# Two-part float32r scores on half the array's rows, with paired heads in two of four attentions

**Trace summary.** The page is one execution under the profiler, slowest core; times in us unless marked ns, Lnnn a source line. Parts: engine busy times, 40 slices in busy tenths (PEclk is TensorE's granted clock), DMA queues, the critical chain, the costliest instruction groups (busy, mean ns, idle before and its releaser), DMA issues. The chain is left out here.

```text
span 3891.2 us, 68356 instructions
## 1 busy us (share of the span) xinstructions
PE 3272.1 (84%) x18661; PEld 1421.2 (37%) x18662; DVE 2802.1 (72%) x9321; ACT 2370.3 (61%) x3825; POOL 209.2 (5%) x691
## 2 busy tenths in 40 slices
PE   6667588887787788849779999999976999999979
PEld 5455233333333333335432322222233333333346
DVE  3435799899999899942268888888865777777731
ACT  1322588788888788821127777777753666666631
POOL 0001000000000000010000000000010000000011
PEclk8657799899999889979979999999987999999989
DMA  4522200000000000000140000000004000000000
GB/s 136 164 74 66 74 9 16 9 9 9 17 9 9 9 9 16 2 33 0 44 138 17 17 17 17 17 17 9 17 1 130 16 16 15 15 15 15 15 1 22
DMA packets 85065, 120.38 MB, mean 31 GB/s; under 512 B 13072, under 2 KB 70426, under 8 KB 84253
## 3 DMA queue, kind: packets, MB, share of 16 engines
q1 hardware_dynamic: 79613, 111.25, 9.4%
q10 hardware_dynamic: 5152, 5.71, 0.5%
HBM read 66.70 MB, written 49.69 MB: 30 GB/s over the span
## 5 line engine op out<-in xcount | busy, mean ns | idle before, releaser
L919 DVE TENSOR_REDUCE part_max<-ps 128x1 f32<-128x1024 f32 (+1 forms) x1024 | 1085.8, 1101 | 217.5 <-PE ps L788 208.6
L887 ACT ACTIVATE work<-ps 128x512 f32<-128x512 f32 (+1 forms) x1856 | 1046.8, 595 | 314.9 <-PE ps L804 268.5
L804 PE MATMUL ps<-q_stack,k_stack 99*128 99x512 bf16 (+1 forms) x1856 | 662.1, 388 | 45.6 <-ACT work L887 30.6
L788 PE MATMUL ps<-k_stack,q_stack 97*128 97x512 bf16 (+1 forms) x2048 | 559.6, 366 | 51.5 <-DMA k_stack<-k_rows 44.2
L1244 ACT ACTIVATE work<-ps 128x512 f32<-128x512 f32 (+1 forms) x832 | 465.5, 601 | 185.7 <-PE ps L1142 184.9
L817 PE MATMUL ps<-work,v_head 128*32 128x512 f32 (+1 forms) x3712 | 536.3, 608 | 0.0
L1139 PE MATMUL ps<-q_stack,k_stack 99*128 99x512 bf16 (+1 forms) x832 | 341.9, 411 | 136.9 <-ACT work L1244 120.1
L1304 DVE MAX8 cand<-hT 128x8 f32<-128x80 f32 (+1 forms) x2560 | 419.7, 227 | 33.8 <-ACT hT L1228 33.0
L1304 DVE MAX8 cand<-scratch 128x8 f32<-128x80 f32 (+1 forms) x2560 | 410.6, 227 | 43.6 <-ACT scratch L1228 34.9
L804 PEld LDWEIGHTS ps<-q_stack,k_stack 99*128 99x128 bf16 (+1 forms) x1856 | 154.7, 97 | 696.8 <-ACT work L887 602.1
L1118 PE MATMUL ps<-k_stack,q_stack 97*128 97x512 bf16 (+1 forms) x1024 | 240.7, 362 | 132.9 <-ACT scratch L1228 55.9
(11 more groups left out here) (181 smaller groups left out, 3234.7 us busy)
## 6 DMA issues: line engine op xcount, KB each, us to landing
q_stack<-q_rows SPq DMA_DIRECT2D x64, 384.0 KB, 3.7
q_rows<-work SPq DMA_DIRECT2D x32, 384.0 KB, 2.5
k_stack<-k_rows SPq DMA_DIRECT2D x32, 384.0 KB, 4.4
k_rows<-work SPq DMA_DIRECT2D x28, 384.0 KB, 2.5
k_stack<-k_rows SPq DMA_DIRECT2D x32, 300.2 KB, 4.1
q_rows<-work SPq DMA_DIRECT2D x32, 256.0 KB, 2.9
k_rows<-work SPq DMA_DIRECT2D x28, 256.0 KB, 2.9
q_stack<-max_T SPq DMA_DIRECT2D x384, 1.0 KB
```

The lines of the kernel that those rows point to most:

```text
L788: last = nc.tensor.matmul(ps[:, bank + (k0 - lo) // 512, 0:w], q_stack[0:A_ROWS, e, q:q + P], k_stack[0:A_ROWS, e, k0:k0 + w], start=True, ...
L804: nc.tensor.matmul(out, k_stack[0:B_ROWS, e, u * P:u * P + w], q_stack[0:B_ROWS, e, c * QC:(c + 1) * QC], start=True, stop=True).then_inc( ...
L887: act.activation(probs[0:w, slot_of(e, c, u), :], ps[0:w, bank_of(e, c, u), :], ACT.Exp).then_inc(p_ok, 1)
L919: nc.vector.reduce_max(part_max[:, c % 2, a:a + 1], s, axis=AX.X).then_inc(a_read, 1)
```

**Timings so far.**

- time, median of 3 runs: 3888.73 us (3883.98 to 3913.4)
- profiled execution: time / span: 3892.69 / 3891.2 us
- TensorE busy: 3272.1 us, 84%
- TensorE weight loads: 1421.2 us, 37%
- VectorE busy: 2802.1 us, 72%
- ScalarE busy: 2370.3 us, 61%
- GpSimd busy: 209.2 us, 5%
- mean granted TensorE clock: 0.906

**Reference program.**

```python
# block 0: h = _self_attn(...) in windows of 128, then
scores = jnp.einsum('bqhd,bkhd->bhqk', q, k) / jnp.sqrt(jnp.float32(D))
top_s, top_i = jax.lax.top_k(scores, TOPK)          # TOPK = 16
attn = jax.nn.softmax(top_s, axis=-1)
...
# block 1: self attention over 2048 tokens
attn = jnp.einsum('bnhd,bmhd->bhnm', q, k) * SCALE
attn = jax.nn.softmax(attn, axis=-1)
sa = jnp.einsum('bhnm,bmhd->bnhd', attn, v).reshape(Bx, Nx, C)
...
attn_c = jnp.einsum('bnhd,bshd->bhns', qc, kc) * SCALE
attn_c = jnp.where(context_mask[:, None, None, :], -jnp.inf, attn_c)
attn_c = jax.nn.softmax(attn_c, axis=-1)
```

**Change tried.** The parts of q and k become float32 values of 12 significant bits, two in place of three, split on VectorE by multiplying with 2^12 + 1. Three products (high x high, high x low, low x high) stand on 3 x 16 = 48 rows, and are multiplied as float32r. Heads with an even number have partitions 0 to 63 of the stacks, heads with an odd number 64 to 127, and each score matmul names its half of the array's rows in `tile_position`. Self and masked attention go through two heads at once in the order of `UNIT_AT`, so that the unit whose `stage_a` is run ahead is of the other head, on the other half, than the unit whose `stage_b` is run; `stage_a` is spread in single matmuls over the `stage_b` blocks. The split of the maxima and the last multiplication move from VectorE to GpSimd there. `q_stack` has one slot for each half and is loaded in two pieces of 1024 queries, `k_stack` has two slots for each half. Window and top-k attention keep their order. Semaphores are released and cleared after each attention. The diff, cut to its core:

```diff
@@ -43,9 +44,11 @@
 SCALE = 0.25
 EPS = 1e-6
 GROW = 32
-STACK = 6 * D
-Q_ROWS = ((0, 3, 0), (3, 2, 1), (5, 1, 2))
-K_ROWS = ((0, 3, 0), (3, 2, 0), (5, 1, 0))
+SPLIT = 2.0 ** 12 + 1.0
+STACK = 3 * D
+Q_ROWS = ((0, 0, 2), (2, 0, 1))
+K_ROWS = ((0, 0, 1), (1, 0, 2))
+TILE_ROWS = 64
 MASK_ROW = STACK
 MAX_ROW = STACK + 1
 A_ROWS = STACK + 1
...
         v_head = sb("v_head", [P, 2, NT, GROW])
-        q_stack = sb("q_stack", [P, 2, TOK], BF16)
-        k_stack = sb("k_stack", [P, 2, TOK], BF16)
+        q_stack = sb("q_stack", [P, TOK])
+        k_stack = sb("k_stack", [P, 2, TOK])
+        q_round = q_stack[:, :].bitcast(F32R)
+        k_round = k_stack[:, :, :].bitcast(F32R)
         work = sb("work", [P, PT_SLOTS * QC])
         o_acc = sb("o_acc", [P, 2, QC])
...
+                            nc.vector.scalar_tensor_tensor(up, x, SPLIT, x, ALU.mult, ALU.subtract).then_inc(step, 1)
+                            wait(dve, put[s], 32 * ((j0 + j) // 2))
                             dve.wait_ge(step, 2 * (j0 + j) + 1)
-                            nc.vector.tensor_copy(part_b[:, s, 1, 0:n], part_rest[:, s, 0:n]).then_inc(step, 1)
+                            nc.vector.scalar_tensor_tensor(part_12[:, s, 0, 0:n], x, SPLIT, up, ALU.mult, ALU.subtract).then_inc(step, 1)
                             dve.wait_ge(step, 2 * (j0 + j) + 2)
-                            nc.vector.tensor_tensor(part_b[:, s, 2, 0:n], part_rest[:, s, 0:n], part_b[:, s, 1, 0:n],
-                                                    ALU.subtract).then_inc(split_ok, 1)
+                            nc.vector.tensor_tensor(part_12[:, s, 1, 0:n], x, part_12[:, s, 0, 0:n], ALU.subtract).then_inc(split_ok, 1)
                         else:
                             w = min(P, kv_n - j * P)
                             dve.wait_ge(v_ps, v0 + j + 1)
...
+        def rows_of(e, n):
+            return slice(TILE_ROWS * e, TILE_ROWS * e + n)
+
+        def load_q(sp, h, e, to, queries, landed):
+
+            sp.dma_start(q_stack[rows_of(e, STACK), to],
+                         q_dram[bass.ds(h * D, D), :, queries].rearrange("d s n -> (d s) n")).then_inc(landed, 16)
+
+        def load_k(sp, h, e, slot, nk, landed):
+
+            sp.dma_start(k_stack[rows_of(e, STACK), slot, 0:nk],
+                         k_dram[bass.ds(h * D, D), :, 0:nk].rearrange("d s n -> (d s) n")).then_inc(landed, 16)
...
+                                                    q_round[rows_of(e, A_ROWS), w * P:(w + 1) * P],
+                                                    k_round[rows_of(e, A_ROWS), 0, w * P:(w + 1) * P], start=True, stop=True,
+                                                    tile_position=(TILE_ROWS * e, 0))
...
+        UNIT_AT = ((0, 0), (0, 1), (1, 0), (1, 1), (0, 2), (0, 3), (1, 2), (1, 3))
...
+            pieces = [(a, k0) for a in range(NA) for k0 in range(*halves[a % 2], 512)]
+            at_block = [round(u * len(pieces) / KB) for u in range(KB + 1)]
...
+                    def load_head(p, par, e):
+                        load_k(sp, 2 * p + e, e, par, nk, loaded[e])
+                        load_q(sp, 2 * p + e, e, slice(0, TOK // 2), slice(0, TOK // 2), loaded[e])
...
+                    def split_maxima(unit):
+                        g = number(unit)
+                        pool.wait_ge(neg_ok, g + 1)
+                        wait(pool, mT_ok, g)
+                        pool.sem_inc(passed, 1)
+                        nc.gpsimd.tensor_copy(max_parts[:, 0:QT], neg_max[:, 0:QT]).then_inc(part_ok, 1)
+                        pool.wait_ge(part_ok, g + 1)
+                        nc.gpsimd.tensor_tensor(max_parts[:, QT:2 * QT], neg_max[:, 0:QT], max_parts[:, 0:QT], ALU.subtract
+                                                ).then_inc(parts_ok, 1)
+
+                    def divide(unit):
+                        h, e, c = place(unit)
+                        here = slice((unit[2] % 2) * QT, (unit[2] % 2 + 1) * QT)
+                        pool.wait_ge(inverse, number(unit) + 1)
+                        nc.gpsimd.tensor_tensor(tok[:, c * QT:(c + 1) * QT, bass.ds(h * D, D)], o_sum[:, here, 0:D],
+                                                o_rec[:, here, :].to_broadcast([P, QT, D]), ALU.mult).then_inc(o_step, 1)
...
+                    def score(unit, n):
+
+                        h, e, c = place(unit)
+                        a, k0 = pieces[n]
                         lo, hi = halves[a % 2]
-                        bank = 2 * (a % 2)
-                        q = c * QC + i * P
-                        for k0 in range(lo, hi, 512):
-                            w = min(512, hi - k0)
-                            last = nc.tensor.matmul(ps[:, bank + (k0 - lo) // 512, 0:w], q_stack[0:A_ROWS, e, q:q + P],
-                                                    k_stack[0:A_ROWS, e, k0:k0 + w], start=True, stop=True)
-                        last.then_inc(a_ready, 1)
-
-                    def transpose_max(h, e, c):
-                        g = NQC * h + c
+                        w = min(512, hi - k0)
+                        w += w % 2
+                        q = c * QC + (a // 2) * P
+                        last = nc.tensor.matmul(ps[:, 2 * (a % 2) + (k0 - lo) // 512, 0:w], q_round[rows_of(e, A_ROWS), q:q + P],
+                                                k_round[rows_of(e, A_ROWS), unit[1], k0:k0 + w], start=True, stop=True,
+                                                tile_position=(TILE_ROWS * e, 0))
+                        if k0 + 512 >= hi:
+                            last.then_inc(a_ready, 1)
...
+                    def stage_b(unit, u):
+
+                        h, e, c = place(unit)
+                        nc.tensor.matmul(ps[:, bank_of(unit, u), :], k_round[rows_of(e, B_ROWS), unit[1], u * P:(u + 1) * P],
+                                         q_round[rows_of(e, B_ROWS), c * QC:(c + 1) * QC], start=True, stop=True,
+                                         tile_position=(TILE_ROWS * e, 0)).then_inc(st_ok, 1)
...
+                    def emit(unit, first, a_on):
+                        g = number(unit)
+                        prev, nxt, far = before(unit), ahead(unit, 1), ahead(unit)
+                        pe.wait_ge(mrow_in, 32 * (g + 1))
                         for gi, grp in enumerate(groups):
-
-                            u_values = 1 if uneven else 2
-
-                            a_here = a_after[gi] if a_on else []
-                            a_at = ahead(h, e, c, 2)
-                            stage_b(h, e, c, grp[0])
-                            if not uneven:
-                                for a in a_here[:1]:
-                                    stage_a(*a_at, a)
-                            stage_b(h, e, c, grp[1])
-                            for a in a_here[0:1] if uneven else a_here[1:2]:
-                                stage_a(*a_at, a)
-                            for u in (1, 2, 3):
-                                if u > 1:
-                                    stage_b(h, e, c, grp[u])
-                                if u == u_values and gi:
-                                    values(h, e, c, groups[gi - 1])
-                                elif u == u_values and not first:
-                                    values(*prev, groups[-1])
-                            if gi == 0 and mx:
-                                transpose_max(*mx)
-                            if gi == 1 and not first:
-                                transpose_out(*prev)
-                            for a in a_here[1:] if uneven else a_here[2:]:
-                                stage_a(*a_at, a)
-                            for u in grp[4:]:
-                                stage_b(h, e, c, u)
+                            for u in grp:
+                                here = list(range(at_block[u], at_block[u + 1])) if a_on else []
+                                for n in here[:1]:
+                                    may_score(far, n)
+                                wait(pe, p_ok, KB * g + u - 1)
+                                for n in here[:1]:
+                                    score(far, n)
+                                stage_b(unit, u)
+                                for n in here[1:]:
+                                    may_score(far, n)
+                                    score(far, n)
+                                if u == grp[u_values] and gi:
+                                    values(unit, groups[gi - 1])
+                                elif u == grp[u_values] and not first:
+                                    values(prev, groups[-1])
+                                if u == 3 and is_unit(unit, a_on):
+                                    transpose_max(nxt)
+                                if u == 7 and not first:
+                                    transpose_out(prev)
...
+                            w += w % 2
```

(128 more changed lines are left out.)

335 lines of the change are left out of this document (144 added, 191 removed).

**After the run.** The kernel now needs 15.5% more time.

| | before | changed |
|---|---|---|
| time, median of 4 runs | 3894.95 us (3883.98 to 3913.4) | 4608.2 us (4481.2 to 4741.49) |
| ratio of the shorter executions | | 1.155, 95% interval 1.143 to 1.168 |
| profiled execution: time / span | 3892.69 / 3891.2 us | 4741.49 / 4739.8 us |
| mean granted TensorE clock, profiled | 0.906 | 0.717 |

The four executions of the changed kernel took 4481, 4524, 4692 and 4741 us at mean clocks of 0.782, 0.775, 0.725 and 0.717: the ratio is that of the two short ones, which is 608 us more than before, and the profiled execution is the longest of all, so some of its stages are too long.

The account below looks back on a forecast made before the run. The prediction took TensorE to set the pace in self attention before the change and VectorE after it. Its terms, 3889 - 130 - 90 + 20 + 45 = 3734, gave a forecast of 3730 us, range 3560 to 4000.

Parts of the forecast that it names:

- Top-k attention was put at 20 us more: Top-k attention: nothing pairs, VectorE busy 830 of 900 us and TensorE 726, float32r weights twice the bytes; 20 us added.
- Self attention was to fall to 12 us a unit and save 130 us: Self attention: overlapped scores leave VectorE setting the pace at 10.5 us, 12 with stalls, saving 130 us in 64 units.
- the 0.3 us that was put: Self attention: estimated time for a pair of overlapping score matmuls, giving 5 us a unit in place of 10.8.
- the 308 to 368 ns: Self attention: TensorE busy time added per score matmul, 213 ns of streaming and most of the rest weight load.
- the 14.1 us of the prediction: Self attention: time of a unit before the change, from 1,024 exponentials as 64 units of 16 blocks.
- Masked attention was to save 90 us: Masked attention: TensorE busy 673 of 700 us; about 1.4 us less per unit saves 90 us.
- Window attention was put at 45 us more: Window attention: 512 short score matmuls in rows of 16 on one half of the array, estimated 45 us more.
- The strongest way to the other side: Score matmuls: float32r streams no faster than an f32 pass, 610 ns; pairs gain nothing, about 4150 us; chance of slower 0.21.
- its 400 us for top-k attention: Top-k attention, if float32r streams slowly: 29 unpaired matmuls a unit cost 0.22 us more each, 400 us in 64 units.

**Why the prediction was wrong.**

**The main cause.** The score matmuls went from 97 or 99 rows of the array to 49 or 51, and where they run one after another TensorE was granted its lower clock for much of the time. The kernel before with nothing changed for time but those rows, in bf16 and in its own order, took 4720 and 4734 us in its two shortest executions in place of 3903: 824 us, more than the 608 us that the whole change cost in its own two shortest (4481 and 4524 us against 3895). Its top-k attention went from 1225 us at a mean clock of 0.92 to 1556 us at 0.65; with 65 rows it was 1321 us at 0.82. In the changed kernel it is 1725 us at 0.61, and 1592 us at 0.62 when its scores are bf16. The records of the granted clock know two levels, full (2.4 GHz) and half (1.2 GHz), and the means are averages of the two over time. At the lower one everything on TensorE is slower, the values matmuls too, which the change left alone: in top-k attention 691 ns a matmul before, at a mean clock of 0.92, and 1002 ns after, at 0.61.

The Trainium skill, "TensorE: Matmul & The Clock Gate", Part 1, says that the throttled clock is the default and that activity releases it, and its table gives two levels. The trace agrees on the two levels. But TensorE was busy 96% of the top-k stage on 49 rows and 81% of it on 97 rows, and had the lower clock in the busier one: how much of the time TensorE was busy did not decide here, the rows did.

**Top-k attention was put at 20 us more, and this step failed.** It was argued that it pairs nothing, that VectorE sets its pace and TensorE has slack. The slack was real at clock 0.92 (TensorE busy 991 of 1225 us) and gone at 0.61 (1693 of 1725 us). Measured in the profiles it cost 500 us (I estimate at least 434 in the shorter executions: with only the scores of self and masked attention as bf16, the same top-k attention took 1733 us in an execution that was 74 us longer than that kernel's shortest): 331 us come with the rows alone, 36 more with halves and new loads (1592 against 1556, two kernels), and 133 with the type. The sum took every duration at the clock of before; no term stood for the clock.

**Self attention was to fall to 12 us a unit and save 130 us.** That the two kinds of scores overlap on the two halves was right: they start within 0.01 us of each other, and the next pair follows 0.34 us later, near the 0.3 us that was put. Two things failed. First, the 308 to 368 ns that a score matmul adds to busy time were read as a stream of 213 ns with a weight load behind it. The load was hidden: two bf16 matmuls in a row, each with its load, take 0.60 us together, 0.39 and 0.21, and what costs is the tail of 0.18 us (0.39 less 0.21) before each wait. Second, TensorE was not the pace alone. With the pairs in bf16, at clock 0.98, TensorE's busy time fell from 808 to 661 us and the stage took 834 us in place of 831; TensorE now waits for ScalarE (136 us of idle time in that stage by its releasers) and VectorE (29 us), and they for it (175 and 170 us). Only masked attention gained, 43 us. With float32r at the full clock a unit takes 13.7 us, and 13.0 before (831 us by 64; the 14.1 us of the prediction came from a stretch of 900 us that held more than the stage). At half the clock it takes 20.2 us, and so the stage grew by 244 us in the profiled execution, the longest of the four; in the shorter ones less, by the same estimate 90 to 110 us for self and masked attention together.

**Masked attention was to save 90 us** and lost 40 in the profile. **Window attention was put at 45 us more** and took 82: the direction was right, and the size was off by the type, as with bf16 scores it took 36 us more.

**The strongest way to the other side was that float32r streams slower, with 4150 us.** The side was right, the mechanism was not, and that its 400 us for top-k attention lie near the measured ones is luck. Four float32r matmuls in a row, 1602 columns together, take 1.70 us at the lower clock, 1.34 of them for the columns at 1.2 GHz, one a cycle, and 0.36 for the start and the tail. What the type does cost is its load and the change of type. The load of 128 columns takes 183 ns in place of 98 at the full clock, and the second matmul after a wait follows the first at 0.34 us and not at 0.21. Float32r scores on 97 rows in self and masked attention, with their order as before, cost 67 and 60 us at clock 0.98 and 1.00. In top-k attention the bf16 matmul behind a float32r one starts 0.73 us after it at the lower clock, and 0.41 us behind a bf16 one.

**What stays open.** With bf16 scores everywhere the changed kernel took 4230 us, which takes back about 270 of the 608 us, and on 49 rows float32r goes with a lower clock than bf16 in self attention (0.72 against 0.98 when paired, the 0.72 from the longest execution), while on 97 rows it goes with 0.98. So the type adds to the effect of few rows; by what, was not told apart. Why the changed kernel's executions differ by 260 us, with stretches of self attention at either clock from the same code, was not found either. With the heads in the old order, so that only half of the float32r scores have a partner on the other half, self attention fell to clock 0.62 and the kernel took 5363 us. In bf16 self attention has 0.98 with all scores paired on the halves, and 0.79 with 49 rows and none paired: two matmuls of 49 rows at once keep the clock better than one.

**What to carry to other kernels.**

When a change narrows matmuls, take the granted clock of each stage as a term of the sum: in these runs fewer rows lowered the speed of everything on TensorE, at times to half, also of what the change does not touch, and most of all in the stage where the narrow matmuls had no partner. Top-k attention, with TensorE idle for 19% of it at a mean clock of 0.92, had almost no slack left at 0.61. And before work is taken off the busiest engine, look at what its idle gaps wait for: with paired bf16 scores self attention gave up 146 us of TensorE time and took 834 us in place of 831, with ScalarE, VectorE and TensorE waiting for each other block by block.

**What the runs showed of the hardware.**

- The granted clock followed the rows of the matmuls at the same instructions and columns: in top-k attention 0.92, 0.82 and 0.65 with 97, 65 and 49 rows. The lower level also came in long stretches in self attention, with the same code before and after it: clock 0.50 from 3100 to 3300 us after clock 1.00 at 2800 us.
- Matmuls on rows 0 to 63 and 64 to 127 ran at once, both of 512 columns, with starts 0.00 to 0.01 us apart, in float32r.
- A float32r matmul is one record and streams a column per cycle like bf16 (1602 columns in 1.70 us at the lower clock, start and tail included), but the first after a wait is followed more slowly: by another float32r pair after 0.34 us at the full clock, and by a bf16 matmul after 0.73 us where it is 0.41 us behind a bf16 one, at the lower clock. Timelines of the changed kernel and of the kernel before, at the lower clock; the first line is a row of three matmuls of 512 columns and one of 66:

```profile
1336.31 1.70 PE L1192 MATMUL ps<-k_stack,q_stack 49*128 49x512 f32 x4
...
1338.14 0.79 PE L1214 MATMUL ps<-q_stack,k_stack 51*128 51x512 f32 x1
...
1338.87 0.61 PE L1218 MATMUL ps<-neg_ident,scratch 128*128 128x128 bf16 x4
```

```profile
1103.09 0.62 PE L1139 MATMUL ps<-q_stack,k_stack 99*128 99x512 bf16 x1
...
1103.50 0.63 PE L1142 MATMUL ps<-neg_ident,scratch 128*128 128x128 bf16 x4
```
